# A pre-norm attention and SwiGLU layer: 11 equal positions for a group of heads, and the attention output turned by VectorE

## The diff under test

A group has 11 positions in place of 14. The turned scores of a unit begin at position 7 and go on into positions 0 to 5 of the next group. All four value products of the unit before run together at position 8. One PSUM bank moves from the turned to the natural scores. The attention output is no longer copied by ScalarE and turned by TensorE, divided and turned again: VectorE transposes 32x32 squares out of the bank `o`, divides in SBUF and transposes the squares back into `oT`; the rows of the output projection's weight are reordered on the host to match. The k projections move from group 1 to group 0, gate 0 to group 2, and the `qx` and `kx` loads are cut into heads 0-7, 8-11 and 12-15. The diff, without the bookkeeping of semaphores and banks:

```diff
 
-NAT_BANKS, ST_BANKS = 2, 3
+NAT_BANKS, ST_BANKS = 3, 2
...
-POS = 14
+POS = 11
 HB, HT = NB // 2, T // 2
...
-
-PE_AT = {"max_T": 1,
-         "q": 2, "q_swap": 4, "o_T1": 7, "on_T": 9, "w_o": 12,
-         "k": 2, "k_swap": 3, "xn2_T": 8, "gate0": 11, "up0": 13,
-         "gate1": 4, "up1": 6, "gate2": 8, "up2": 12,
-         "down0": 4, "down1": 4, "down2": 6, "down3": 8, "o_T0": 9}
-DVE_AT = {"q": 2, "q_swap": 4, "norm1": 7, "add_x": 13, "spread": 13,
-          "means": 1, "k": 3, "centre0": 5, "centre1": 6, "k_swap": 4, "gate0": 12, "up0": 13,
-          "gate1": 6, "up1": 7, "gate2": 13, "up2": 13,
-          "add_y": 8, "norm0": 13}
-
-POOL_ORDER = ["root2", "part0", "causal0", "part1", "max", "part2", "causal1", "causal2"]
-ACT_AT = {"max": 3,
-          "values": 3, "o_copy1": 4, "q0": 7, "on_T": 9, "q1": 12,
-          "xn2_T": 8, "k0": 6, "tanh0": 11, "k1": 9,
-          "tanh1": 4, "o_copy0": 8, "tanh2": 10}
+
+
+
+
+ST_AT = 7
+PV_AT = 8
+PV_ORDER = (0, 1, 3, 2)
+MAX_AT = 2
+
+
+def turned_at(p):
+
+    if p >= ST_AT:
+        return 0, p - ST_AT
+    return (1, p + POS - ST_AT) if p + POS - ST_AT < NS else None
+
+
+PE_AT = [{"q": 0, "q_swap": 4, "k": 6, "k_swap": 10},
+         {"w_o": 4},
+         {"xn2_T": 1, "gate0": 4, "up0": 5, "gate1": 7, "up1": 9, "gate2": 10},
+         {"up2": 0, "down0": 4, "down1": 5, "down2": 6, "down3": 7}]
+DVE_AT = [{"q": 1, "q_swap": 5, "k": 7, "turn1": 10, "k_swap": 10},
+          {"norm1": 0, "back": 1, "add_x": 5, "spread": 6, "means": 7, "centre0": 9, "centre1": 10},
+          {"gate0": 6, "up0": 6, "gate1": 8, "up1": 9, "turn0": 10},
+          {"gate2": 0, "up2": 1, "add_y": 8, "norm0": 9}]
+POOL_ORDER = [["causal0", "causal1", "part0", "causal2", "part1", "max", "part2"],
+              ["causal0", "part0", "causal1", "causal2", "part1", "part2", "root2", "max"],
+              ["causal0", "causal1", "causal2", "max"],
+              ["causal0", "causal1", "causal2", "max"]]
+ACT_AT = [{"max": 3, "q0": 7, "q1": 9},
+          {"max": 3, "values": 1, "k0": 2, "k1": 6},
+          {"max": 3, "xn2_T": 2, "tanh0": 5, "tanh1": 8},
+          {"max": 3, "tanh2": 0}]
...
-        o_sb = sb("o_sb", [P, 2, T])
-        denom = sb("denom", [P, NB, 8])
-        o_nat, oT = sb("o_nat", [P, NB, D]), sb("oT", [P, T])
+
+        o_tok, o_nat = sb("o_tok", [P, 2, SQ, 2, 2 * DH]), sb("o_nat", [P, SQ, 2, 2, DH])
+        denom = sb("denom", [P, 2, SQ, 2])
+        oT = sb("oT", [P, T])
...
-                    pe.wait_ge(oc_done, 2 * b + g // 2)
+                    pe.wait_ge(ot_done, 2 * b + g // 2)
...
-            def o_T(b, t):
-                pe.wait_ge(oc_done, 2 * b + t + 1)
-                four_T(m_b[t], lambda i: o_sb[:, t, P * i:P * i + P], ot_done)
-
-            def on_T(b):
-                pe.wait_ge(onat_done, 2 * b + 2)
-                four_T(m_b[1], lambda i: o_nat[:, i, :], ont_done)
-
...
-                        if p < NN and not (last and g == G - 1):
+                        if not (last and g == G - 1):
                             ng = (g + 1) % G
                             nb_ = b + 1 if g == G - 1 else b
+                            if p == 0 and ng != 1:
+                                pe.wait_ge(heads_in[max(0, ng - 1)], 48 * nb_ + 32)
                             if p == 0 and first and g == 0:
-                                pe.wait_ge(pair_in[0], 32)
-                            if p == 0 and ng % 2 == 0:
-                                pe.wait_ge(pair_in[ng // 2], 48 * nb_ + 32)
+                                pe.wait_ge(heads_in[0], 32)
                             nat_step(u + 1, ng, p)
...
-                        if p == PE_AT["max_T"]:
+                        if p == MAX_AT:
...
-                        if p in PV_AT and not (first and g == 0):
-                            for kb in PV_AT[p]:
-                                pv_step(u - 1, (g - 1) % G, kb, b - 1 if g == 0 else b, first if g else False)
-                        if last and g == 3 and p == 12:
-                            pv_step(u, g, 0, b, False)
...
+                                st_step(u - 1, b, (g - 1) % G, i)
+                        if p == PV_AT and not (first and g == 0):
+                            for kb in PV_ORDER:
+                                pv_step(u - 1, (g - 1) % G, kb, b - 1 if g == 0 else b, first if g else False)
 
             def keep_warm(n, out):
...
 
-            for kb in (1, 3, 2):
+            for i in range(POS - ST_AT, NS):
+                st_step(B * G - 1, L, G - 1, i)
+            for kb in PV_ORDER:
...
                                   ALU.mult).then_inc(rot_done, 1)
 
+            def squares(t, k):
+
+                return o_tok[:, t, k, :, :].rearrange("p k s e -> p (k s e)")
+
+            def turn(t, k):
+
+                dve.transpose(squares(t, k), o_b[:, 32 * k.start:32 * k.stop]).then_inc(ot_done, 1)
+
+            def invert(t, k, n):
+
+                dve.wait_ge(ot_done, n)
+                dve.reciprocal(denom[:, t, k, :], o_tok[:, t, k, :, DH]).then_inc(denom_done, 1)
+
+            def divide(t, k, n):
+
+                dve.wait_ge(denom_done, n)
+                dve.tensor_tensor(o_nat[:, k, t, :, :], o_tok[:, t, k, :, 0:DH],
+                                  denom[:, t, k, :].unsqueeze(3).broadcast_to([P, k.stop - k.start, 2, DH]),
+                                  ALU.mult).then_inc(onat_done, 1)
+
+            def turn_back(k, n):
+
+                dve.wait_ge(onat_done, n)
+                dve.transpose(oT[:, 32 * k.start:32 * k.stop],
+                              o_nat[:, k, :, :, :].rearrange("p k t s e -> p (k t s e)")).then_inc(oT_done, 1)
+
+            ALL = slice(0, SQ)
+
+            def turn_pair(b, t):
+                dve.wait_ge(pv_done, G * b + 2 * t + 2)
+                turn(t, ALL)
+
             def normalise(b, t):
-
-                dve.wait_ge(ot_done, 2 * b + t + 1)
-
-                o4 = m_b[t][:, :].rearrange("p (i a s e) -> p i a s e", i=NB, a=UH, s=2)
-                dn = denom[:, :, :].rearrange("p i (a s) -> p i a s", s=2)
-                dve.reciprocal(dn, o4[:, :, :, :, DH]).then_inc(denom_done, 1)
-                dve.wait_ge(denom_done, 2 * b + t + 1)
-                on = o_nat[:, :, :].rearrange("p i (t s a e) -> p i t s a e", t=2, s=2, a=UH)
-                for s in range(2):
-                    last = dve.tensor_tensor(on[:, :, t, s, :, :], o4[:, :, :, s, 0:DH],
-                                             dn[:, :, :, s].unsqueeze(3).broadcast_to([P, NB, UH, DH]), ALU.mult)
...
+            early, late = slice(0, SQ // 2), slice(SQ // 2, SQ)
+            n = 2 * L + 2
+            dve.wait_ge(pv_done, G * B)
+            turn(1, early)
+            turn(1, late)
+            invert(1, early, n)
+            invert(1, late, n + 1)
+            divide(1, early, n)
+            divide(1, late, n + 1)
+            turn_back(early, n)
+            turn_back(late, n + 1)
...
-            def o_copy(b, t):
-
-                copy_out(o_sb[:, t, :], o_b[:, :], pv_done, G * b + 2 * t + 2, oc_done)
-
-            def on_T(b):
-                copy_out(oT[:, :], m_b[1][:, :], ont_done, b + 1, ontc_done)
-
...
+            for i in range(POS - ST_AT, NS):
+                exp_step(B * G - 1, G - 1, i)
...
@@ -938,13 +949,13 @@
                         centre1(2)
                     if first and g == 2:
                         centre1(3)
-                    for job in POOL_ORDER:
-                        if job == "root2" and g == 1 and not first:
+                    for job in POOL_ORDER[g]:
+                        if job == "root2" and not first:
                             root2(b - 1)
-                        if job.startswith("part") and g < 2 and not last:
+                        if job.startswith("part") and not last:
                             split_rot(b + 1, g, int(job[-1]))
-                        if job.startswith("causal"):
-                            causal(u, g, int(job[-1]))
+                        if job.startswith("causal") and not (first and g == 0):
+                            causal(u - 1, (g - 1) % G, int(job[-1]))
...
@@ -1001,25 +1014,25 @@
                 for run in range(len(RUNS)):
                     store_run(b, w, run)
 
-            def load_half(b, t, w):
-
+
+            LOADS = [(0, 8, 1), (8, 12, 2), (12, 16, 3)]
+
+            def load(b, t, w):
+
+                h0, h1, g = LOADS[t]
                 if isinstance(b, int) and b == 0:
-                    n = 16 * len(RUNS) * (t + 1)
+                    n = 16 * len(RUNS) * (min(t, 1) + 1)
+                    h0 = UH if t == 0 else h0
                 else:
                     n = 16 * len(RUNS) * (b + 2)
                     if w == 0:
-                        sp.wait_ge(st_done, NS * (G * (b - 1) + 2 * t + 2))
-                        sp.dma_start(qx[XR:XR + MR, 8 * t:8 * t + 8, :], zeros[0:24, :]).then_inc(pair_in[t], 16)
```

(126 more changed lines are left out.)

120 lines of the change are left out of this document (48 added, 72 removed).

## The program it belongs to

```python
B, T, D, H = x.shape[0], 512, 128, 16     # the batch is 4, DH = 8
def attn(X, W_q, W_k, W_v, W_o):
    Q, K, V = X @ W_q.T, X @ W_k.T, X @ W_v.T          # split into 16 heads of 8
    Qr, Kr = rope(Qh, cos, sin), rope(Kh, cos, sin)
    scores = einsum('bhqd,bhkd->bhqk', Qr, Kr) * DH ** -0.5
    scores = where(causal, finfo.min, scores)
    heads = einsum('bhqk,bhkd->bhqd', softmax(scores), Vh)
    return heads.reshape(b, t, d) @ W_o.T
def ffn(x, w_gate, w_up, w_down):                       # int32 weights times 1/127, HIDDEN = 384
    return (silu(x @ wg.T) * (x @ wu.T)) @ wd.T
x = x + attn(layernorm(x), ...)
x = x + ffn(layernorm(x), ...)
```

## Where the time went without the edit

| | |
|---|---|
| time, median of 3 runs | 262.39 us (259.94 to 262.45) |
| profiled execution: time | 259.91 us |
| profiled execution: span | 258.1 us |
| mean granted TensorE clock in the span | 0.954 |

### One profiled run, no edit

How to read it: one execution, slowest core, us unless ns; L and a number is a source line. 1 busy time by engine, 2 the same in 40 slices (tenths; PEclk the granted TensorE clock), 3 DMA queues, 4 the chain that set the end, 5 groups by cost and what they waited for, 6 DMA issues and landing times.

```text
span 258.1 us, 4934 instructions
## 1 busy us (share of the span) xinstructions
PE 222.4 (86%) x1582; PEld 114.9 (45%) x1582; DVE 168.5 (65%) x352; ACT 124.6 (48%) x260; POOL 108.8 (42%) x207
## 2 busy tenths in 40 slices
PE   7468799867979999799699998996999999998785
PEld 2232254322525454344365552543373644554374
DVE  1744879673546596867657877676467896822564
ACT  4006327145365474474626572837055845647231
POOL 7894015979250439280405184625004434044110
PEclk9985679995999999999999999999799999999999
DMA  6703770300720072107301603054003500001001
GB/s 179 245 0 92 174 105 0 124 5 2 186 61 4 6 124 81 44 3 190 62 4 42 120 9 122 0 128 121 2 24 83 65 4 3 0 4 41 3 0 41
DMA packets 16650, 16.16 MB, mean 63 GB/s; under 512 B 1752, under 2 KB 15288, under 8 KB 16632
## 3 DMA queue, kind: packets, MB, share of 16 engines
q1 hardware_dynamic: 16632, 15.93, 25.2%
HBM read 8.59 MB, written 6.95 MB: 60 GB/s over the span
## 4 chain that ended last, share of the span: by engine, by line
PE 46%; POOL 13%; DMA 12%; DVE 12%; issue 7%; ACT 5%; SPq 3%; POOLq 0%; DVEq 0%; ACTq 0%
PE o L214 10%; PE nat L187 8%; DMA k_scr<-parts 6%; PE st L200 6%; DVE m_row L495 5%; PE nat L182 5%; DMA kx<-k_scr 5%; ACT pT L733 3%; PE misc L282 3%; PE misc L241 3%; PE misc L230 3%; POOL xn L929 3%; POOL pT L897 3%; PE misc L274 2%; POOL rstd L920 2%
## 5 line engine op out<-in xcount | busy, mean ns | idle before, releaser
L495 DVE TENSOR_REDUCE m_row<-nat 128x1 f32<-128x512 f32 (+3 forms) x176 | 107.8, 639 | 48.0 <-PE nat L187 46.4
L733 ACT ACTIVATE pT<-st 128x512 f32<-128x512 f32 x160 | 85.8, 602 | 52.9 <-PE st L200 52.4
L897 POOL TENSOR_SCALAR_AFFINE_SELECT pT<-pT 128x512 f32<-128x512 f32 (+1 forms) x80 | 41.3, 544 | 72.7 <-ACT pT L733 72.6
L187 PE MATMUL nat<-kx,qx 128*128 128x512 bf16 (+3 forms) x256 | 63.5, 310 | 0.0
L200 PE MATMUL st<-qx,kx 128*128 128x512 bf16 (+3 forms) x256 | 57.3, 302 | 4.9 <-ACT pT L733 4.3
L182 PE MATMUL nat<-mask,ident 128*128 128x128 bf16 (+2 forms) x176 | 44.5, 253 | 13.0 <-DVE m_row L495 5.7
L214 PE MATMUL o<-pT,v_aug 128*32 128x256 f32 (+3 forms) x512 | 44.5, 463 | 1.7 <-POOL pT L897 1.7
L182 PEld LDWEIGHTS nat<-mask,ident 128*128 128x128 bf16 x176 | 17.0, 98 | 51.3 <-DVE m_row L495 26.2
L200 PEld LDWEIGHTS st<-qx,kx 128*128 128x128 bf16 x256 | 22.4, 98 | 21.1 <-ACT pT L733 11.2
L187 PEld LDWEIGHTS nat<-kx,qx 128*128 128x128 bf16 x256 | 24.3, 100 | 13.2 <-issue 4.1
L214 PEld LDWEIGHTS o<-pT,v_aug 128*32 128x32 f32 x512 | 12.8, 111 | 20.7 <-issue 10.3
(11 more groups left out here) (109 smaller groups left out, 220.5 us busy)
## 6 DMA issues: line engine op xcount, KB each, us to landing
qx<-q_scr SPq DMA_DIRECT2D x7, 384.0 KB
kx<-k_scr SPq DMA_DIRECT2D x7, 384.0 KB
q_scr<-parts SPq DMA_DIRECT2D x3, 384.0 KB, 2.5
k_scr<-parts SPq DMA_DIRECT2D x3, 384.0 KB, 4.6
x_sb<-in_x SPq DMA_DIRECT2D x1, 768.0 KB, 7.8
q_scr<-parts SPq DMA_DIRECT2D x3, 256.0 KB, 2.5
k_scr<-parts SPq DMA_DIRECT2D x3, 256.0 KB, 4.7
out<-x SPq DMA_DIRECT2D x3, 256.0 KB, 2.4
```

What stands on the lines that cost most here:

```text
L187: mm = pe.matmul(o3[:, a, :], qx[:, h, P * j:P * j + P], kx[:, h, 0:w], start=False, stop=True, skip_group_check=True)
L495: dve.reduce_max(m_row[:, g % 2, NB * a0 + j:NB * (a0 + n - 1) + j + 1:NB], nat_b[NAT_SEQ[g * NN + i]][:, 0:n * w].rearrange("p (a k) -> p ...
L733: act.activation(pT[:, g % 2, i, 0:w], st_b[ST_SEQ[g * NS + i]][:, 0:w], ACT.Exp, scale=SCALE).then_inc(exp_done, 1)
L897: pool.affine_select(out=v, in_=v, compare_op=ALU.is_ge, fill=0.0, base=0, pattern=[[0, hi - lo], [1, P]], channel_multiplier=-1).then_inc ...
```

## Expected

TensorE was taken to bound the kernel, busy 48.2 of 53.0 us in a stretch about one batch long. The terms summed as 262.4 - 7.6 - 3 + 2 + 1 = 254.8, so about 255 us, range 245 to 265.

## Timing with the edit

The edit cost 2.3% of the run time.

| | before | after |
|---|---|---|
| time, median of 4 runs | 261.72 us (259.94 to 262.45) | 267.50 us (265.04 to 268.24) |
| ratio, 95% interval | | 1.0229 (1.0170 to 1.0289) |
| span of the profiled execution | 258.1 us | 266.4 us |
| mean granted TensorE clock | 0.954 | 0.949 |

A forecast was written before the change was run, and what follows sets the result against it.

The forecast's parts named there:

- Twelve transposes per batch, 7.6 us, all on the path: TensorE loses eight transposes of `o_sb` and four of `o_nat` per batch: 1.9 us per batch, 7.6 us over four.
- VectorE's three transposes at no cost: VectorE gains three 512-column transposes per batch, about 2 us, on an engine with 14 us free: put at no cost.
- The third natural bank, 3 us: TensorE's 3.9 us of waits for row maxima should mostly go with a third natural bank, perhaps 3 us gained.
- Two turned banks, 2 us: TensorE's 3.1 us wait for exponentials should grow with only two turned banks; 2 us added.
- the strongest way to the other side: Two turned banks tie TensorE to ScalarE and VectorE: 0.9 us in 15 unit intervals, 268 us; slower by over 1%: 0.18.
- The key loads, left as they were: TensorE's 5.5 us of waits for `kx` loads left unchanged; scratch store still begins in group 2, load has fewer positions.
- The last unit, 1 us: At the last unit, turned scores run longer with nothing beside them; 1 us added.

## Looking back

### Why the prediction was wrong

**The main cause.** The kernel after is slower because ScalarE's first cast of the keys was put, in group 1, in front of the copy of the turned maxima and of the exponentials left over from the unit before, while the sum that it casts comes late from GpSimd. In batch 0 GpSimd does 5.2 us of layer norm before that sum; ScalarE stood 8.0 us and TensorE 8.1 us. In batches 1 and 2 the output projection stood 2.0 us. Moving the cast one position, behind the copy, took the ratio to the old kernel from 1.023 to 1.011 and left 7.5 us of the stall; putting the sum ahead of the norm as well took it to 0.993 and the longest wait to 2.3 us. Each ratio is to the old kernel on the same chip. Together the two orders are worth 3.0% by these ratios and 2.2% by the medians: the whole loss of 2.3%, or a little more. The prediction's sum has no term for this; it looked at what the engines do, and not at what now stands behind what in a queue. No run put the cast behind the left-over exponentials, where the old kernel has it, so how much of the stall hangs on that place alone stays open.

**"Twelve transposes per batch, 7.6 us, all on the path."** This is the step that failed. TensorE was busy for 91% of a middle batch, and the prediction took a busy engine for one that sets the time by itself, so that 1.9 us less work per batch had to be 1.9 us less time. With VectorE's transposes alone put into the old kernel, order and banks untouched, the time was 261.0 us against 259.3, a ratio of 1.013 (0.995 to 1.032). In a group where about 1.1 us of TensorE's work had gone, TensorE idled 1.5 us more, and its wait for VectorE's row maxima rose from 0.2 to 1.4 us. In the new order the work removed is real, but little of it is won: a batch at full clock has 2.8 us less of TensorE's work than in the old kernel (48.3 to 45.4 us) and is as long (53.1 us); with both orders mended it is 1.6 us shorter (51.5). The whole sum had the new kernel 7.6 us ahead of the old one; with both orders mended it stood level by the medians, 260.5 against 260.4 us.

**VectorE's three transposes at no cost.** The size was right: a transpose of 512 columns takes 0.71 us out of PSUM and 0.70 out of SBUF, where 0.69 was put. The cost was not nil where they stand close together: with the transposes alone in the old kernel, TensorE's waits for row maxima in a middle batch rose from 1.8 to 2.9 us.

**The third natural bank, 3 us.** Right, and about the right size: over the four stretches from batch 0 to the last batch TensorE's waits for row maxima fell from 4.9 us in the old kernel to 2.1 in the new one. In the new order the bank is worth more than that. With the banks put back to two natural and three turned it took 275.1 us, and TensorE waited 3.6 to 4.5 us per stretch for row maxima where the new kernel has 0.4 to 0.7.

**Two turned banks, 2 us; the strongest way to the other side.** The prediction put this as a wait spread over every step, 0.9 us in each unit. The waits for exponentials came as one stall of 8.1 us in batch 0, and in batches 1 and 2 they stayed at 0.2 us, against 0.3 in the old kernel. Giving the turned scores a third bank shortened the stall by only 1.1 us. The time named there, 268 us, is close to the 267.5 measured, but for another reason: how far TensorE may run ahead matters little when ScalarE itself stands for 8 us in its own queue. That the number was near is chance.

**The key loads, left as they were.** The prediction left their 5.5 us of waiting as it was. Of the old kernel's three waits those of 2.0 and 2.4 us are gone in batches 1 and 2 of the new one, and that of 1.1 us in batch 0 grew to 3.8. It stayed at 3.2 with both orders mended, and was 1.1 again with GpSimd's norm at the end of the groups. In batches 1 and 2 other waits came in their place that the prediction never looked at, for the copy of the maxima, the second norm and the gates, some 5 us per batch. The last batch shows this best, because the old kernel had almost no waits there: its units 12 to 14 took 32.7 us with TensorE idle for 0.6, and now take 36.1 us with 5.1 idle. None of the mended kernels shortened that stretch (36.0 to 36.1 us in each), and no run took these small waits away one by one, so what they are worth singly stays open. These 3.4 us are nearly half of the 8.3 us between the two spans, and are still there with both orders mended; the loss was made up in the batches before.

**The last unit, 1 us.** Right: the stretch behind its copy of the maxima grew by 0.7 us, from 29.7 to 30.4.

The Trainium skill says in "Trainium Architecture — The Big Picture", section "Inside one NeuronCore", that each engine has its own instruction stream and that engines meet only through semaphores. The trace agrees: nothing but the order inside ScalarE's stream tied the copy of the maxima to the sum on GpSimd, and one position in that order took the wait of the output projection from 2.0 to 0.3 us.

### What to carry to other kernels

When an order is packed tighter, look at every instruction that waits for another engine and ask what stands behind it in its own queue: here one cast in front of a copy and the left-over exponentials, with a late sum before it, made a kernel 2.3% slower that is level with the old one, or a little faster, without it. A busy share of 90% does not make an engine the bound; take the work away alone, and see whether its time or only its idle time changes. Look at the first round of a loop by itself, since work that is done only there, such as a norm of later batches, can meet an order that was tuned on the middle.

### What the runs showed of the hardware

In these traces TensorE's granted clock sometimes falls to its lower level right after a pause of TensorE, so a wait can cost more than its length. In the trace of after, two stretches of 4 us in which TensorE was busy for 1.2 us, each with the stretch that follows:

```profile
103.00:107.00 4.00, 1.23 (x8) 0.34 (x6) 3.66 (x6) 1.94 (x6) 2.53 (x3) 1.00 0.00 0
107.00:111.00 4.00, 4.00 (x22) 2.79 (x23) 1.96 (x6) 1.51 (x3) 2.04 (x5) 0.60 0.54 200
...
157.00:161.00 4.00, 1.22 (x7) 0.45 (x7) 3.54 (x6) 1.93 (x5) 2.42 (x3) 1.00 0.00 0
161.00:165.00 4.00, 3.94 (x35) 2.46 (x38) 2.59 (x8) 1.29 (x3) 2.82 (x5) 1.00 0.54 200
```

After the first the clock was at its lower level, 1.2 GHz of 2.4, for most of the next 4 us; after the second, the same wait in the next batch, it was not. The same program thus differs from batch to batch: 53.9 us at 0.97 and 53.1 at 1.00. With the norm at the end of the groups, the cast behind the copy and the root moved, the pause was shorter (TensorE busy for 2.9 of 4 us) and both batches ran at 1.00. With the cast alone moved a later stretch of 4 us in batch 1 had TensorE busy for 1.8 us, and the next 4 us ran at 0.58. The Trainium skill, "TensorE: Matmul & The Clock Gate", section "What's actually happening", says that the clock is set by how busy TensorE has been of late; the first pause above agrees, and the two together show besides that a pause of this size does not always bring the fall.

VectorE's transpose of 128 x 512 float32 out of PSUM takes 0.71 us, about as long as its multiplication of the same size out of PSUM (0.68 us in the same kernel). The page of the profile has one row for this line with a mean of 644 ns, but that mixes seven transposes of this size with two of 128 x 256 (428 ns). Kept apart, the seven are:

```profile
L550 DVE STREAM_TRANSPOSE o_tok<-o 128x512 f32<-128x512 f32 x7 | 4.9, 706 | 0.0
```
